# Layer 1 of a four-layer network: another order of steps within a sequence on TensorE, ScalarE and VectorE, and VectorE's tables built after the first sequence's rows are added

### What is the reference?

```python
xn = _layernorm(x, axis=-1)
x = x + _L1_attn_ref(xn, ...) + _L1_ffn_ref(xn, ...)

def _L1_attn_ref(x, Wqkv, bqkv, gq, gk, Wout, bout, gout):      # 16 heads of 8
    qkv = x @ Wqkv.T + bqkv
    q, k, v = jnp.split(qkv, 3, axis=-1)
    q, k = rmsnorm(q, gq), rmsnorm(k, gk)
    q, k, v = (split(q), split(k), split(v))
    q, k = apply_rope(q, cos, sin), apply_rope(k, cos, sin)
    qf, kf = jax.nn.relu(q), jax.nn.relu(k)
    vpad = jnp.concatenate([v, jnp.ones_like(v[..., :1])], axis=-1)
    vk = jnp.einsum('bhlp,bhld->bhpd', vpad, kf)
    res = jnp.einsum('bhpd,bhld->bhlp', vk, qf)
    attn = res[..., :-1] / (res[..., -1:] + EPS_LIN)
    return rmsnorm(attn @ Wout.T + bout, gout)

def _L1_ffn_ref(x, W_r, W_k, W_v, mu_r, mu_k):
    x_prev = ...                                  # x one token earlier
    xr = mu_r * x + (1.0 - mu_r) * x_prev
    xk = mu_k * x + (1.0 - mu_k) * x_prev
    r = jax.nn.sigmoid(xr @ W_r.T)
    k_act = jnp.square(jax.nn.relu(xk @ W_k.T))
    return r * (k_act @ W_v.T)
```

### What was edited?

The steps themselves stay what they were. Their order within an iteration changes on three engines; ScalarE's `own_part` is split into a call for xk and one for xr; and VectorE's preparation becomes a function that is called in iteration -1, after `add_rows(0)`.

```diff
 # TensorE
                     if now:
                         project_qkv(i, (0, 1))
+                    if after:
+                        turn_rows(i + 1)
+                    if now:
+                        project_qkv(i, (2, 3))
                     if before:
                         turn_attention(i - 1)
-                    if now:
-                        project_qkv(i, (2, 3))
-                    if after:
-                        turn_rows(i + 1)
-                    if before:
-                        project_out(i - 1)
                     if now:
                         key(i)
                     if after:
                         mean(i + 1)
                     if before:
-                        y_mean_squares(i - 1)
+                        project_out(i - 1)
                     if now:
                         receptance(i)
-                        value(i)
+                    if before:
+                        y_mean_squares(i - 1)
                     if after:
                         variance(i + 1)
                     if now:
+                        value(i)
+                    if after:
+                        ln_spread(i + 1)
+                    if now:
                         turn_queries(i)
                         keys_times_values(i)
-                    if after:
-                        ln_spread(i + 1)
                     if before:
                         y_spread(i - 1)
                     if now:
 # ScalarE
                     if now:
-                        own_part(i)
+                        own_part(i, "xk")
                         copy_qkv(i, (0, 1))
-                    if before:
-                        copy_attention(i - 1)
-                    if now:
+                        own_part(i, "xr")
                         copy_qkv(i, (2, 3))
                         square_qk(i)
                     if before:
-                        project_bias(i - 1)
+                        copy_attention(i - 1)
                     if now:
                         key(i)
                         qk_deviation(i)
                     if before:
-                        y_deviation(i - 1)
-                    if now:
-                        receptance(i)
+                        project_bias(i - 1)
                     if after:
                         square(i + 1)
-                    if now:
-                        keys(i)
+                    if before:
+                        y_deviation(i - 1)
                     if after:
                         ln_deviation(i + 1)
                     if now:
+                        receptance(i)
+                        keys(i)
                         queries(i)
 # VectorE
-                dve.memset(qkv[:, :, :, 3 * D:QW], 1.0).then_inc(s("prep"), 1)
...
+                def prepare():
+                    dve.memset(qkv[:, :, :, 3 * D:QW], 1.0).then_inc(s("prep"), 1)
...
                         mixes(i)
                     if after:
                         add_rows(i + 1)
+                    if i == -1:
+                        prepare()
                     if now:
                         mean_squares(i)
                         norm_qk(i)
+                        turn_parts(i)
+                    if after:
+                        invert_deviation(i + 1)
                     if now:
-                        turn_parts(i)
                         rotate(i)
                     if before:
                         invert_y(i - 1)
+                    if after:
+                        normalise(i + 1)
                     if now:
                         gate_mix(i)
                         mix_into_x(i)
-                    if after:
-                        invert_deviation(i + 1)
                     if i + 2 < B:
                         add_pairs(i + 2, 0)
                     if now:
                         own_heads(i)
                     if i + 2 < B:
                         add_pairs(i + 2, 2)
-                    if after:
-                        normalise(i + 1)
                     if before:
                         project_into_x(i - 1)
```

More of the change, by code:

```diff
@@ L1545, in copy_attention, with own_part @@
                     act.activation(attnT, PS[2][:], ACT.Copy).then_inc(s("attnT"), 1)
-                def own_part(b):
+                def own_part(b, which):
                     act.wait_ge(s("xn"), b + 1)
[L1550 to L1553, removed]
+                    to, m, used = {"xk": (xk, "L1_ffn_mu_k", "k"), "xr": (xr, "L1_ffn_mu_r", "r")}[which]
+                    if b:
+                        act.wait_ge(s(used), b)
+                    act.activation(to, cols(xn, b), ACT.Copy, scale=vec[m]).then_inc(s(which + "_part"), 1)
                 def square_qk(b):
@@ new lines, in prepare @@
+                def prepare():
+                    dve.memset(qkv[:, :, :, 3 * D:QW], 1.0).then_inc(s("prep"), 1)
+                    for i, g in enumerate(("L1_attn_gq", "L1_attn_gk")):
+                        grow = rows[g][:].rearrange("p (h w) -> p h w", w=HD)
+                        gswap = rows[g][:].rearrange("p (h w two) -> p h w two", w=HD // 2, two=2)[:, :, :, ::-1]
+                        for t in range(TPB):
+                            c = const("rope_cos")[:, t * HD:(t + 1) * HD].unsqueeze(1).broadcast_to([P, H, HD])
+                            n = const("rope_sin")[:, t * HD:(t + 1) * HD].rearrange("p (w two) -> p w two", two=2).unsqueeze(1).broadcast_to([P, H, HD // 2, 2])
+                            dve.tensor_tensor(table_c[:, t, i * D:(i + 1) * D].rearrange("p (h w) -> p h w", w=HD), grow, c, ALU.mult).then_inc(s("prep"), 1)
+                            dve.tensor_tensor(table_s[:, t, i * D:(i + 1) * D].rearrange("p (h w two) -> p h w two", w=HD // 2, two=2), gswap, n, ALU.mult).then_inc(s("prep"), 1)
+                    for i, m in enumerate(("L1_ffn_mu_r", "L1_ffn_mu_k")):
+                        dve.tensor_scalar(one_minus[:, i:i + 1], vec[m], -1.0, 1.0, ALU.mult, ALU.add).then_inc(s("prep"), 1)
+                    dve.wait_ge(s("prep"), 1 + 4 * TPB + 2)
+                    rest, piece = normed.rearrange("p t c -> p (t c)")[:, 0:3 * D], sq.rearrange("p t c -> p (t c)")[:, 0:3 * D // 2].bitcast(BF16)
+                    bias = rows["L1_attn_bqkv"][:]
+                    for i in range(3):
+                        if i:
+                            dve.tensor_tensor(rest, rest if i == 2 else bias, piece, ALU.subtract).then_inc(s("rest"), 1)
+                            dve.wait_ge(s("rest"), i)
+                            dve.wait_ge(s("qkv_pieces"), i)
+                        dve.tensor_copy(piece, rest if i else bias).then_inc(s("piece"), 1)
+                        dve.wait_ge(s("piece"), i + 1)
+                        if i:
+                            dve.scalar_tensor_tensor(qkv_pieces[:], piece, ident[:, i:i + 1], qkv_pieces[:], ALU.mult, ALU.add).then_inc(s("qkv_pieces"), 1)
+                        else:
+                            dve.tensor_scalar(qkv_pieces[:], piece, ident[:, 0:1], None, ALU.mult).then_inc(s("qkv_pieces"), 1)
```

### What did one profiled run look like?

How to read it: one execution, slowest core, us unless ns; L and a number is a source line. 1 busy time by engine, 2 the same in 40 slices (tenths; PEclk the granted TensorE clock), 3 DMA queues, 4 the chain that set the end, 5 groups by cost and what they waited for, 6 DMA issues and landing times.

```text
span 1194.9 us, 18959 instructions
## 1 busy us (share of the span) xinstructions
PE 941.3 (79%) x5370; PEld 680.5 (57%) x5370; DVE 758.7 (63%) x1838; ACT 435.4 (36%) x920; POOL 492.8 (41%) x563
## 2 busy tenths in 40 slices
PE   7847688589688768888784688999487888888886
PEld 5623233479678635665461455988263787774342
DVE  1984433467456657777545234777466899886887
ACT  3412122455345346666441233333021333323232
POOL 2047777710374067740001710121641999990000
PEclk9858899799799969888796888999677999998999
DMA  9999977488588511110060710111110000000000
GB/s 237 167 163 153 146 214 276 127 212 210 148 226 229 152 44 49 51 34 1 1 211 7 227 49 17 56 54 47 44 32 1 1 2 1 1 2 9 18 18 27
DMA packets 166652, 109.48 MB, mean 92 GB/s; under 512 B 13153, under 2 KB 154817, under 8 KB 166578
## 3 DMA queue, kind: packets, MB, share of 16 engines
q1 hardware_dynamic: 155042, 85.90, 31.8%
q0 software_dynamic: 10592, 21.55, 7.0%
q10 hardware_dynamic: 944, 1.14, 0.3%
HBM read 56.84 MB, written 51.71 MB: 91 GB/s over the span
## 4 chain that ended last, share of the span: by engine, by line
PE 40%; DVE 25%; POOL 11%; DMA 8%; issue 7%; ACT 4%; DVEq 2%; SPq 1%; ACTq 1%; POOLq 0%
DVE arena L2525 5%; PE psum L1259 5%; PE psum L1270 4%; POOL arena L2180 4%; DMA work<-Xs 4%; PE psum L952 3%; PE psum L942 3%; PE psum L945 2%; POOL arena L2175 2%; POOL arena L2369 2%; DVEq L1189 2%; DMA arena<-kernel_pad 2%; PE psum L1249 2%; POOL arena L2360 2%; DVE work L1336 1%
## 5 line engine op out<-in xcount | busy, mean ns | idle before, releaser
L1130 POOL DMA_INDIRECT token_rows<-Ys,place x96 | 95.1, 990 | 144.8 <-SPq L1232 70.9
L910 POOL DMA_INDIRECT Xs<-token_rows,place x128 | 127.6, 997 | 39.9 <-issue 33.8
L2432 PE MATMUL psum<-work,xn 128*128 128x512 f32 x128 | 66.9, 657 | 16.6 <-DVEq L2529 16.5
L1249 PE MATMUL psum<-cst,work 128*128 128x128 f32 x296 | 56.5, 301 | 29.1 <-DMA work<-Xs 28.3
L1259 PE MATMUL psum<-work,xn 128*128 128x128 f32 x512 | 72.7, 287 | 4.8 <-ACT xn L1311 3.6
L1293 ACT ACTIVATE work<-psum 128x512 f32<-128x512 f32 (+1 forms) x104 | 49.2, 473 | 69.4 <-PE psum L1249 69.2
L2525 DVE SCALAR_TENSOR_TENSOR arena<-psum,arena 128x128 f32<-128x128 f32 x256 | 69.2, 343 | 4.2 <-DVE arena L2525 3.8
L1259 PEld LDWEIGHTS psum<-work,xn 128*128 128x128 f32 x512 | 65.2, 200 | 9.0 <-issue 8.4
L1270 PE MATMUL psum<-xn,work 128*128 128x128 f32 x512 | 68.6, 278 | 0.0
L1192 DVE COPY xn<-arena 128x256 f32 x128 | 32.4, 295 | 55.0 <-issue 55.0
L1270 PEld LDWEIGHTS psum<-xn,work 128*128 128x128 f32 x512 | 63.3, 195 | 0.2
(11 more groups left out here) (419 smaller groups left out, 2310.0 us busy)
## 6 DMA issues: line engine op xcount, KB each, us to landing
Xs<-arena SPq DMA_DIRECT2D x32, 516.0 KB, 14.5
work<-Xs SPq DMA_DIRECT2D x64, 258.0 KB, 3.5
Ys<-work SPq DMA_DIRECT2D x64, 256.0 KB, 2.5
arena<-kernel_pad SPq DMA_DIRECT2D x8, 1024.0 KB
Xs<-token_rows,place POOLq DMA_INDIRECT x160, 5.2
Xs<-arena SPq DMA_DIRECT2D x10, 256.0 KB, 5.4
work<-Xs SPq DMA_DIRECT2D x40, 64.0 KB, 1.9
Ys<-work SPq DMA_DIRECT2D x40, 64.0 KB, 1.6
```

The lines of the kernel that those rows point to most:

```text
L910: pool.indirect_dma_start(out=Xs0[h], out_offset=bass.IndirectOffsetOnAxis(ap=place0[k][:, t:t + 1], axis=0), in_=xrow[:, t, :], in_offset ...
L1130: pool.indirect_dma_start(out=four_rows(t)[:, k, :], out_offset=None, in_=Ys0[t // TH], in_offset=bass.IndirectOffsetOnAxis(ap=place0[k][: ...
L1249: last = pe.transpose(PS[r % 2][:, j * P:(j + 1) * P], rows_in[:, r % 4, j, 0:D], ident)
L2432: pe.matmul(PS[4 + n % 4][:], cols(xn, b)[:, t * P:(t + 1) * P], experts[:, 4 * D * i:4 * D * (i + 1)], start=True, stop=True).then_inc(s( ...
```

### How long did it take before?

| what | value |
|---|---|
| median of 3 runs | 1200.69 us (1199.53 to 1204.66) |
| time of the profiled execution | 1197.8 us |
| its span in the trace | 1194.9 us |
| TensorE busy, whole span | 941.3 us (79%) |
| VectorE busy, whole span | 758.7 us (63%) |
| ScalarE busy, whole span | 435.4 us (36%) |
| 500 to 520 us, TensorE / VectorE / ScalarE busy | 16.03 / 15.25 / 13.53 us |

### Did it help?

Slower: a run takes 0.88% more time than it did.

| | before | after |
|---|---|---|
| median | 1200.69 us (5 runs, 1195.71 to 1204.66) | 1209.76 us (5 runs, 1207.3 to 1212.25) |
| ratio | | 1.0088, 95% interval 1.0058 to 1.0119 |
| time of the profiled execution | 1197.8 us | 1212.25 us |
| its span | 1194.9 us | 1210.5 us |

The kernel became slower by 9.1 us (7 to 14 us by the interval). The profiled execution of the kernel after was the slowest of its five, so the traces lie further apart than the medians: 15.6 us in span, of which layer 1 alone, from the start of VectorE's first instruction to the start of its last division, takes 12.8 us (187.7 instead of 174.9 us). The rest lies in stages that are the same in both kernels: 4.0 us less ahead of layer 1 and 6.8 us more behind it.

A forecast was written before the change was run, and what follows sets the result against it. No engine is full in layer 1; a loop of waits between three engines sets the time. Terms -4.6 at the start, +1, +6.25 and +0.6 sum to about +3.3 us, or 1204 us, 8 times in 10 between 1192 and 1212.

The forecast's parts named there:

- The mechanism of the forecast: Layer 1's sequences: square-root table reloaded just ahead of qk_deviation; late sigmoid delays value(), ln_spread(), so turn_queries() starts about 1.9 us later.
- The gain at the start: Layer 1's start: tables built behind add_rows(0), beside mean, squares and variance, so first xn comes earlier; 4.6 us gained, once.
- the price of a middle sequence: Layer 1's loop: new order walked with old durations gives 20.8 to 21 us, about 1.25 more; five make 6.25.
- The ends of the stage: Layer 1's second and last sequences: lengthened less than the middle ones, +1 us for the second and +0.6 at the last.
- The way to the other side: Layer 1: table load and late sigmoid hidden, sequence about 18.3 us, kernel about 1187; faster by over 0.5% given 0.20.

The follow-up runs named there:

- the shorter filling: Changed kernel with extra unread 128x256 TensorE matmuls, one behind receptance(i) and two behind variance(i+1), instead of 128x384 with one and three: 1205.96 us, ratio 1.0052.

### Why the kernel became slower and the forecast was only partly right

A "middle sequence" is the mean time from one rotation of q and k to the next over the five sequences in the middle of the stage: 19.73 us before, 22.15 us after. In TensorE's loop value() multiplies the squared keys of the ffn, ln_spread() spreads the layer norm's factors, turn_queries() transposes the queries for attend(), and variance() gives the layer norm's mean squares.

**The main cause is the place of ScalarE's two table loads, with the sigmoid behind all square roots.** Behind the square root for q and k, the new order has the bias, the squares, the square roots for the attention output and for the layer norm, and only then the sigmoid on ScalarE. A middle sequence had two loads of 1.28 us before and has two after. Before, they came almost wholly beside other work; VectorE's reciprocal of the layer norm waited 0.89 us behind one of them, but without both a sequence was only 0.37 us shorter. Now both stand in the loop that sets the time: one right ahead of the square root that q and k are normalised with, one right ahead of the sigmoid, for which TensorE's value matmul waits, and behind it the turning of the queries. With the sigmoid replaced by a copy, so that no table is changed in the loop (the gate's sigmoid is left out), the changed kernel took 1187.05 us and a middle sequence fell from 22.15 to 18.41 us; the same replacement in the kernel before moved it from 19.73 to 19.36 us and the time to 1197.31 us, no measurable difference. With one root added in an idle place, so that one of the two loads moved out of the loop, the real computation took 1196.45 us, and a middle sequence 20.42 us.

**The mechanism of the forecast was right.** It said that the square-root table would be loaded on the path ahead of the q and k deviation, and that the sigmoid would end about 0.3 us behind the rotation and hold value(), ln_spread() and turn_queries() behind it. In the trace after, the rotation ends at about 503.6 us, the sigmoid at 504.2 us, value() starts at 504.32, and turn_queries() at 507.01. A load takes its turn in ScalarE's order: the one at 518.92 us begins as the activation ahead of it ends (518.91). The Trainium skill, "ScalarE: Activation LUTs", section "What ACT_TABLE_LOAD costs", calls the load a real instruction of the engine and gives it about 1283 ns, with about 1380 ns of draining on top. The trace agrees on the load, 1283 ns each, and not on the rest: the sigmoid starts 0.02 us behind its load (503.58) and the load 0.02 us behind the square root (502.28). The forecast had taken 1.28 us.

**The gain at the start was right.** The forecast put 4.6 us on building the tables behind the first rows' addition. With that part alone the kernel took 4.6 us less (ratio 0.9962, 0.9939 to 0.9984, which is 1.9 to 7.3 us; that the two agree to the tenth is luck), and in the changed kernel the first rotation came 4.1 us earlier within the stage.

**The step that was mis-sized is how long the late sigmoid holds back the turning of the queries, and with it the price of a middle sequence.** The forecast put +1.25 us on each middle sequence; it was +2.42 (22.15 against 19.73). It had turn_queries() start about 1.9 us behind the rotation's end, with TensorE's durations of the kernel before. In the six sequences of the changed kernel from the second to the seventh it started 3.1 to 3.4 us behind it. The sigmoid itself ended 0.3 to 0.6 us behind the rotation, where the forecast had 0.3. The rest is mostly value(): it took 1.10 us in six of eight sequences before, and 2.05 us in all eight after, because TensorE's clock was at its lower level there. variance(), which stands in the loop ahead of the sigmoid, also took up to 1.84 us, where it had taken 1.02 us in most sequences before. Not all that runs at the lower clock is new: turn_queries() took 1.12 us before (504.15) and 1.06 us after (507.01).

In one sequence of a run with extra matmuls in TensorE's idle time the steps from value's start to attend's start ran at full clock and took 4.57 us, where the changed kernel has 6.01; of these 1.4 us the sum lacked value()'s 0.95 us and some of ln_spread(), while the turning had the lower clock in the rows of the kernel before as well.

Windows, with the granted clock third from the right; first the changed kernel over the load, value() and the turns:

```profile
502.39:504.32 1.93, 0.00 (x1) 0.03 (x1) 1.30 (x3) 1.92 (x3) 1.62 (x2) 0.50 0.14 36
504.32:506.37 2.05, 2.05 (x3) 0.91 (x4) 0.00 (x0) 0.37 (x1) 1.44 (x3) 0.50 0.12 32
506.37:508.40 2.03, 2.03 (x11) 2.03 (x11) 1.14 (x2) 0.29 (x1) 1.54 (x2) 0.50 0.22 65
```

Then the kernel before, from the same rotation on, and over its middle sequences, where the changed kernel has 0.83:

```profile
502.87:506.00 3.13, 2.07 (x11) 1.99 (x12) 2.58 (x4) 1.85 (x2) 2.52 (x3) 0.66 0.25 62
463.27:561.90 98.63, 82.86 (x393) 57.46 (x392) 74.50 (x136) 65.73 (x110) 48.29 (x48) 0.90 0.13 34
```

0.50 is TensorE's lower level (1.2 GHz) and 1.00 the upper (2.4 GHz). The changed kernel is at the lower one in all three windows, and what it slows is just what the loop waits for. The clock had fallen before the idle stretch: from 499.50 to 502.39 us it was 0.50 as well. TensorE had stood idle for 1.35 us (until 498.49) and then ran one-column matmuls for 1.19 us, among which the clock fell. What makes it fall is not shown, and the length of the wait ahead of value() alone does not decide it: value() took 2.05 us behind 2.35 us of waiting in the changed kernel, but also about 2.05 us in four of eight sequences behind 0.93 us, with the sigmoid replaced by a copy, and 1.10 us in six of eight behind 1.39 to 1.64 us in the kernel before. In three sequences of two runs with filling matmuls in which value() took 1.10 us, the clock was 0.94 to 1.00 and the sequences took 19.92, 19.04 and 19.37 us, instead of 21.14, 20.67 and 21.14 in the changed kernel. How the 1.17 us that are missing from the forecast divide between the clock and the rest was not measured in the middle sequences: the filling could not hold the clock there. The ends of the stage were forecast too small as well: the second sequence cost +2.8 us (forecast +1) and the last +1.2 (+0.6).

**The sum as measured.** By the trace: -4.1 us at the start, +2.8 for the second sequence, +12.1 for the five middle ones, +1.2 for the last and +0.8 behind it, 12.8 us in all, where the forecast had +3.3. The medians differ by 9.1 us, with an interval of 7 to 14. The forecast had 1204 us as the likeliest and allowed up to 1212, so 1209.76 us lies near the upper end; to what happened, slower by over 0.5%, it gave 0.33, less than to no change (0.47). The direction was right, and the size of the loss was more than twice the one forecast.

**The way to the other side was real, but not taken.** The forecast said that with load and sigmoid hidden a sequence would fall to about 18.3 us and the kernel to 1187. With the sigmoid left out, and so without table loads in the loop, it measured 18.41 us and 1187.05 us. That kernel leaves the loads out and does not hide them, so that the numbers meet so closely is in part luck. The new order does save about 1 us of a sequence with the loads gone from both kernels (18.41 against 19.36); that it comes from project_qkv, which no longer stands behind the division, is likely by the rows but was not tried alone. The loads, with the wait and the lower clock that come with them, cost 3.7 us against it.

**Where a middle sequence's +2.42 us come from**: +1.73 is the load ahead of the q and k deviation with what hangs on it (22.15 minus 20.42, the load moved away), +2.01 is the late sigmoid with the other load and the half clock behind them (20.42 minus 18.41; these three were not taken apart), and -1.32 is the rest of the new order (18.41 against 19.73, of which 0.37 is what the loads cost in the old order).

### What carries over to other kernels?

When steps are reordered on ScalarE, write down the functions that need a table in their new order and mark where a load falls: the number of loads may stay the same while each moves from an idle stretch into the loop. A tiny activation of the coming function in an idle stretch takes such a load off the path; here that turned a loss of 0.9% into a gain of 0.3%. And when a wait ahead of TensorE grows, cost the matmuls behind it at the lower clock too, and check what stands behind them.

### What did the runs show of the hardware?

- A table load does not wait for what its activation waits for. At the start of the stage in the kernel before, the load ran from 428.15 us on, while the square root behind it waited until 430.15 us for TensorE's variance(); in the kernel after the two stand at 417.08 and 419.08 us.

```profile
428.15 1.28 ACT L1615 ACT_TABLE_LOAD   x1
...
430.15 0.26 ACT L1615 ACTIVATE arena<-psum,eps_ln 128x4 f32<-128x4 f32 x1 [0.72 <-PE psum L1473]
```

- Filling matmuls in the gap ahead of value() ran at the lower clock themselves: three of 128x384 took 3.88 us, while one of them, ahead of the mean squares at a granted clock of 1.00, took 0.81 us. The granted clock over them was 0.53 (499.0 to 502.6 us), although two bursts of matmuls of about 1 us each stood ahead of them. value() behind them took 1.02 us in this sequence and up to 1.91 us in the other middle ones; in the sequence shown of the shorter filling (1.92 us) it took 2.05.
- The kernel before bears the lower clock well. Its middle sequences were 19.6 us long at a granted clock of 1.00 (463.27 to 482.85 us), 20.0 us at 0.83 (482.85 to 502.87 us) and 19.6 us at 0.87 (502.87 to 522.43 us).
